# First layer norm on rows of tokens and chunk-by-chunk mixing in an eight-core RWKV block with ternary output layer

**Profiler page.** One profiled execution on the slowest core, in us unless ns is written; L12 is line 12 of the kernel. 1 busy time (PEld: TensorE's weight loads), 2 busy tenths in 40 slices (PEclk: granted clock), 3 DMA queues, 4 the chain that ended last, 5 costly groups with the idle time before them and its releaser, 6 DMA issues.

```text
span 1071.9 us, 19076 instructions; the slowest of 8 cores (1061.1 to 1072.1 us)
## 1 busy us (share of the span) xinstructions
PE 977.7 (91%) x6342; PEld 643.0 (60%) x6342; DVE 608.6 (57%) x903; ACT 401.1 (37%) x737; POOL 143.9 (13%) x230
## 2 busy tenths in 40 slices
PE   5969899979999899999998899999999997799990
PEld 3546566646666566656665566666666664566660
DVE  5888893110115421356898867133555648777897
ACT  4787682424431111012325564311111123565331
POOL 2100001100000002000134634201111200000000
PEclk9989899989999899999999899999999998899995
DMA  9931519999997748993798028998998912200123
GB/s 218 173 86 41 83 28 175 220 211 231 228 203 170 169 93 187 167 288 116 176 192 163 1 75 176 235 233 175 228 194 207 183 32 64 75 1 27 80 86 126
DMA packets 44302, 155.86 MB, mean 145 GB/s; under 512 B 4912, under 2 KB 9136, under 8 KB 44208
## 3 DMA queue, kind: packets, MB, share of 16 engines
q0 software_dynamic: 19872, 74.52, 40.7%
q1 hardware_dynamic: 19152, 54.76, 17.1%
q10 hardware_dynamic: 5184, 25.36, 6.6%
HBM read 195.40 MB, written 21.10 MB: 202 GB/s over the span
## 4 chain that ended last, share of the span: by engine, by line
PE 59%; DMA 15%; DVE 10%; issue 9%; ACT 5%; SPq 1%; DVEq 1%; ACTq 0%; POOL 0%; POOLq 0%
PE ps L563 56%; DMA ffst<-wt_ffn 8%; DMA wsl<-wt_o 3%; DMA zb<-xB 3%; ACT aT L631 2%; DVE x4b L867 1%; DVE X L867 1%; DVE S L928 1%; DMA wts<-w_t 1%; DVE S L925 1%; DVE x4a L867 1%; ACT Xh L720 1%; SPq L327 1%; PE ps L502 1%; PE ps L507 1%
## 5 line engine op out<-in xcount | busy, mean ns | idle before, releaser
L563 PE MATMUL ps<-M,wsl 128*128 128x342 bf16 (+1 forms) x2304 | 347.2, 313 | 27.1 <-POOL M L439 9.4
L563 PEld LDWEIGHTS ps<-M,wsl 128*128 128x128 bf16 x2304 | 228.0, 99 | 146.2 <-issue 33.3
L563 PE MATMUL ps<-mb,wsl 128*128 128x342 bf16 (+2 forms) x1536 | 227.5, 310 | 7.4 <-DVE mb L981 5.0
L563 PE MATMUL ps<-Xh,wsl 128*128 128x342 bf16 (+1 forms) x1536 | 223.6, 308 | 0.0
L563 PEld LDWEIGHTS ps<-mb,wsl 128*128 128x128 bf16 x1536 | 149.9, 98 | 85.1 <-issue 9.3
L563 PEld LDWEIGHTS ps<-Xh,wsl 128*128 128x128 bf16 x1536 | 149.7, 97 | 74.2 <-issue 0.8
L896 DVE TENSOR_TENSOR tmp<-ps,gates 128x342 f32<-128x342 f32 (+1 forms) x48 | 24.6, 512 | 192.7 <-PE ps L563 98.0
L563 PE MATMUL ps<-Xh,w 128*128 128x342 bf16 (+1 forms) x768 | 112.9, 310 | 0.0
L563 PEld LDWEIGHTS ps<-Xh,w 128*128 128x128 fp8e4 x768 | 75.6, 98 | 37.6 <-issue 1.0
L991 DVE TENSOR_TENSOR tmp<-ps,r_t 128x342 f32<-128x342 f32 (+1 forms) x48 | 24.5, 511 | 113.4 <-PE ps L563 113.4
L665 ACT ACTIVATE r_t<-ps 128x342 f32<-128x342 f32 (+1 forms) x48 | 21.9, 456 | 150.0 <-PE ps L563 143.5
(11 more groups left out here) (109 smaller groups left out, 862.3 us busy)
## 6 DMA issues: line engine op xcount, KB each, us to landing
ffst<-wt_ffn SPq DMA_DIRECT2D x64, 512.0 KB, 11.3
wsl<-wt_r POOLq DMA_DIRECT2D x18, 512.0 KB, 10.8
wsl<-wt_k POOLq DMA_DIRECT2D x18, 512.0 KB, 11.5
wsl<-wt_v POOLq DMA_DIRECT2D x18, 512.0 KB, 11.2
X<-xB ACTq DMA_DIRECT2D x12, 688.0 KB, 11.3
x1s<-X ACTq DMA_DIRECT2D x12, 688.0 KB, 10.1
wsl<-wt_o POOLq DMA_DIRECT2D x16, 512.0 KB, 20.5
wsl<-wt_ck POOLq DMA_DIRECT2D x16, 512.0 KB, 17.2
```

Source lines behind the costliest of these rows:

```text
L563: mm = e.matmul(bank(key)[:, lo:W], lhs[:, k, :], rhs, start=(k == 0), stop=(k == CH - 1))
```

**Starting point.**

| quantity | value |
|---|---|
| time, median of 3 runs | 1075.02 us (1074.51 to 1075.51) |
| profiled execution, its own time | 1073.62 us |
| span of the profiled core, core 3 | 1071.9 us on the page (1072.1 us in the trace) |
| PE busy | 977.7 us (91%) |
| DVE, ACT, POOL busy | 608.6, 401.1, 143.9 us |
| mean granted clock, die 0 and die 1 | 0.966 and 0.964 |
| DMA, mean over the span | 145 GB/s |

**Reference program.**

```python
h  = layernorm(x) * ln1_g + ln1_b
hp = h shifted by one token (zero at the start)
xr, xk, xv = (mu * h + (1 - mu) * hp for mu in (mu_r, mu_k, mu_v))
r = sigmoid(xr @ Wr.T); k = xk @ Wk.T; v = xv @ Wv.T
ek = exp(u + k); wkv = ek * v / (ek + 1e-8)
x1 = x + (r * wkv) @ Wout.T
# second norm, mixing and two-layer gated FFN (cr, ck, cv) on x1, residuals, norm
# then y = layernorm(x3 + x3 @ (ternary(W) * scale).T + bias)
```

**Modification.** The first norm moves to rows of tokens. Each block is loaded as three overlapping groups of 128 tokens (rows 0, 128 and 215) by 2048 features. Block 0 takes its mean and variance from bn_stats on VectorE; blocks 1 and 2 from two ScalarE passes with accumulation. ScalarE normalises two row groups and VectorE the third. TensorE then transposes the rows chunk by chunk into PSUM ("lift", three f32 transposes of 128x128 for one chunk), ScalarE applies gain and bias while it copies the chunk out, GpSimd subtracts neighbouring tokens once, and VectorE makes the three mixed operands of the chunk from this difference. The matmuls with ones for the first norm go. The first six weights (slices 0 and 1 of r, k, v) are multiplied chunk by chunk, with lags, as the chunks are mixed, then slices 2 and 3, for one block after another. Twelve weights stay resident for this, none is loaded twice (48 loads), and the remaining slices follow in the order of before.

The diff, with the hunks for renamed semaphores, changed addresses and deleted helper functions left out:

```diff
@@ -17,8 +17,11 @@
 W = 342
 T = 3 * W
 XP = 344
-HEAD = 5
-EARLY = 9
+HEAD = 4
+EARLY = 12
+ROWS = (0, 128, 215)
+FIRST = 6
+LAG = (0, 0, 0, 0, 1, 3)
 TAIL = 4
 FF1 = 12
 LAST = 13
@@ -34,13 +37,9 @@
 
 
 def unit_order():
-    order = [(w, s, b) for b in range(2) for w in "rkv" for s in range(3)]
-    order += [(w, s, b) for s in (3, 4) for w in "rkv" for b in range(2)]
-    order += [(w, s, 2) for w in "rkv" for s in (2, 3, 4)]
+    order = [(w, s, b) for b in range(3) for s in range(HEAD) for w in "rkv"]
     for s in range(HEAD, LAST):
         order += [(w, s, b) for w in "rkv" for b in range(3)]
-        if s < HEAD + 2:
-            order += [(w, s - HEAD, 2) for w in "rkv"]
     order += [(w, s, b) for w in "rkv" for s in range(LAST, SL) for b in range(3)]
     order += [("o", s, b) for b in range(3) for s in range(SL)]
     order += [("ck", s, b) for b in range(3) for s in range(SL)]
...
-    rkv = [7, 8, 9, 10, 11, 12, 13, 16, 17, 7, 10, 13, 8, 11, 16]
-    rkv += [(9, 7, 8, 12, 10, 11, 13)[i % 7] for i in range(39)]
-    freed = rkv[47:54]
+    rkv = [7, 8, 9, 10, 11, 12, 13, 16, 17, 18, 19, 20] + [7 + i % 7 for i in range(36)]
+    freed = rkv[41:48]
     by_o = freed[:4] + list(range(7)) + freed[4:] + [14, 15]
     ring4 = [j for j in by_o if 8 <= j <= 14]
...
@@ -145,6 +141,7 @@
 def build_program():
     nc = bass.Bass("TRN2", target_bir_lowering=False)
 
+    xr = nc.dram_tensor("xr", [T + 1, D], F32, kind="ExternalInput").ap()
     xB = nc.dram_tensor("xB", [3, 128, CH, XP], F32, kind="ExternalInput").ap()
...
     M = at("M", [128, 3, 3, CH, XP], BF16, 33024)
-    za = at("za", [128, CH, XP], F32, 10816)
-    zb = [at(f"zb{j}", [128, 8, XP], F32, 33024 + 11008 * (3 * j + 2)) for j in range(2)]
+    rows = [[at(f"rows{b}_{t}", [128, D], F32,
+                33024 + 11008 * (3 * t + 2) if b == 1 else 8224 + 8192 * t) for t in range(3)]
+            for b in range(2)]
...
@@ -319,12 +320,19 @@
     def sync_prog(e):
         e.dma_start(out=vec[:, :, :], in_=vec_d).then_inc(s_vec, 16)
 
-        for n in range(3):
-            if n == 2:
-                e.wait_ge(s_l1, 48)
-                e.wait_ge(s_zs1, 1)
-            for g in range(8):
-                e.dma_start(out=xz(n, 2 * g, 2), in_=xB[n, :, 2 * g:2 * g + 2, :]).then_inc(s_x[n][g], 16)
+        for t in range(3):
+            for h in range(2):
+                e.dma_start(out=row(0, t)[:, 1024 * h:1024 * h + 1024],
+                            in_=xr[ROWS[t]:ROWS[t] + 128, 1024 * h:1024 * h + 1024]).then_inc(s_xr0[t][h], 16)
+        for b in (1, 2):
+            if b == 1:
+                e.wait_ge(s_w[SLOT[3]], 16)
+            else:
+                e.wait_ge(s_lift, 16)
+                e.wait_ge(s_w[SLOT[8]], 16)
+            for t in range(3):
+                r0 = W * b + ROWS[t]
+                e.dma_start(out=row(b, t), in_=xr[r0:r0 + 128, :]).then_inc(s_xr[b][t], 16)
 
...
+        e.memset(ident[:, :], 0.0).then_inc(s_id, 1)
+        e.wait_ge(s_id, 1)
+        e.affine_select(out=ident[:, :], in_=ident[:, :], pattern=[[-1, 128]], compare_op=ALU.not_equal,
+                        fill=1.0, base=0, channel_multiplier=1).then_inc(s_id, 1)
...
-        e.wait_ge(s_x[0][4], 16)
-        for i in range(EARLY):
...
+        e.tensor_sub(c2["nb"][:, :, :], b_bc, c2["mub"][:, :, :]).then_inc(s_con, 1)
+        e.wait_ge(s_xr0[1][1], 16)
+        for i in range(FIRST):
             load(i)
-        e.wait_ge(s_con, 8)
-        e.wait_ge(s_z, 8)
-        e.tensor_copy(zs1[:, :, :], za[:, :, 2:4]).then_inc(s_zs1, 1)
+        for b in range(3):
+            lo = lo_of("r", b)
+            for c in range(CH):
+                i = CH * b + c
+                e.wait_ge(s_y1, i + 1)
+                if b == 0:
+                    e.tensor_scalar(aT[:, i % 4, 2:3], aT[:, i % 4, 2:3], vec[:, V_MASK, 0:1], None,
+                                    ALU.mult).then_inc(s_mk, 1)
+                    e.wait_ge(s_mk, c + 1)
+                if i >= 2:
+                    wait_mixed(e, i - 2)
+                e.tensor_sub(dif[:, i % 2, lo:W], aT[:, i % 4, lo + 1:343],
+                             aT[:, i % 4, lo:W]).then_inc(s_dif, 1)
+                if b == 0 and c >= 4 and FIRST + c - 4 < EARLY:
+                    load(FIRST + c - 4)
...
+        def lift(b, c):
+            i = CH * b + c
+            if c == 0:
+                e.wait_ge(s_za, 2 * (b + 1))
+                e.wait_ge(s_zd, b + 1)
+            if i >= 2:
+                e.wait_ge(s_y1, i - 1)
+            for t in range(3):
+                tr = e.transpose(ps[6 + i % 2][:, ROWS[t]:ROWS[t] + 128],
+                                 row(b, t)[:, 128 * c:128 * c + 128], ident[:, :])
+            tr.then_inc(s_lift, 1)
...
+        def unit_begin(w, s, b):
             key = (w, s, b)
             u = U[key]
             if u >= 6:
                 e.wait_ge(s_ea if ORDER[u - 6][0] in ON_ACT else s_ed, EV[ORDER[u - 6]])
             li = LOAD[load_key(w, s, b)]
             e.wait_ge(s_w[SLOT[li]], LANDED[li])
...
+        def unit_part(w, s, b, ks):
+            key = (w, s, b)
+            li = LOAD[load_key(w, s, b)]
...
+            for k in ks:
+                if first and w in ("r", "k", "v"):
+                    i = CH * b + k
+                    if w == "r":
+                        e.wait_ge(s_mixr, i + 1)
+                    elif w == "k":
+                        e.wait_ge(s_mixk, i + 1)
+                    else:
+                        e.wait_ge(s_mixv, i + 1)
...
 
         e.wait_ge(s_ones, 1)
-        ln1_stats_folded()
-        ln1_stats(1)
-        for i, key in enumerate(ORDER):
+        e.wait_ge(s_id, 2)
+        lift(0, 0)
+        lift(0, 1)
+        for b in range(3):
+            for step in range(CH + max(LAG)):
+                c = step + (8 if b else 2)
+                if c < CH:
+                    lift(b, c)
+                for (w, s), lag in zip([(w, s) for s in range(2) for w in "rkv"], LAG):
+                    k = step - lag
+                    if k == 0:
+                        unit_begin(w, s, b)
+                    if 0 <= k < CH:
+                        unit_part(w, s, b, [k])
+            for j, (w, s) in enumerate((w, s) for s in range(2, HEAD) for w in "rkv"):
+                unit_begin(w, s, b)
+                for h in range(2):
+                    if b < 2 and j >= 2:
+                        lift(b + 1, 2 * j + h - 4)
+                    unit_part(w, s, b, range(8 * h, 8 * h + 8))
+        for key in ORDER[9 * HEAD:]:
             unit(*key)
-            if i == EARLY - 1:
-                ln1_stats(2)
             if key == ("r", 10, 0):
                 e.wait_ge(s_abt, 1)
-                e.wait_ge(s_ab, 3)
+                e.wait_ge(s_y1, 48)
                 e.matmul(ps[P_SUM][:, 0:1], ones[:, :], absacc1[:, :],
                          start=True, stop=True).then_inc(s_thm, 1)
             if key == ("o", 3, 1):
...
+        def rsqrt1(b, t0, t1):
+            m = 1 + t0 if b == 0 else 3 + b
+            src = mv[:, t0, 1:2] if b == 0 else var[:, b, :]
+            e.wait_ge(*((s_mv, t1) if b == 0 else (s_var1, b)))
+            e.activation(rstd[:, b, t0:t1], src, AF.Ln, bias=_f32(EPS_LN)).then_inc(s_ln1, 1)
+            e.wait_ge(s_ln1, m)
+            e.activation(rstd[:, b, t0:t1], rstd[:, b, t0:t1], AF.Exp, bias=_f32(0.0),
+                         scale=_f32(-0.5)).then_inc(s_rs1, 1)
+
+        def sums1(b, t):
+            q = 6 * (b - 1) + 2 * t
+            e.wait_ge(s_xr[b][t], 16)
+            if q:
+                e.wait_ge(s_sum, q)
+            e.activation(junk[:, :], row(b, t), AF.Copy, scale=_f32(1.0 / D),
+                         accum_out=mean[:, b, t:t + 1]).then_inc(s_sum, 1)
+            e.wait_ge(s_sum, q + 1)
+            e.activation(junk[:, :], row(b, t), AF.Square, scale=_f32(D ** -0.5),
+                         accum_out=var[:, b, t:t + 1]).then_inc(s_sum, 1)
+
+        def z1(b, t):
+            e.wait_ge(s_nmr, 1 + t if b == 0 else 3 + b)
+            e.activation(row(b, t), row(b, t), AF.Identity, bias=nmr[:, b, t:t + 1],
+                         scale=rstd[:, b, t:t + 1]).then_inc(s_za, 1)
+
+        def y1(b, c):
+            i = CH * b + c
+            e.wait_ge(s_lift, i + 1)
+            if i >= 4:
+                wait_mixed(e, i - 4)
+                e.wait_ge(s_dif, i - 3)
+            e.activation(aT[:, i % 4, 0:343], ps[6 + i % 2][:, 0:343], AF.Identity,
+                         bias=vec[:, V_B1, c:c + 1], scale=vec[:, V_G1, c:c + 1]).then_inc(s_y1, 1)
...
+        rsqrt1(0, 0, 1)
+        rsqrt1(0, 1, 2)
+        z1(0, 0)
+        rsqrt1(0, 2, 3)
+        z1(0, 1)
         e.wait_ge(s_vec, 16)
...
+        for b in range(3):
+            for c in range(CH):
+                y1(b, c)
+                if b < 2 and c in ((12, 14, 15) if b == 0 else (8, 10, 12)):
+                    sums1(b + 1, {12: 0, 14: 1, 15: 2}[c] if b == 0 else c // 2 - 4)
```

(173 more changed lines are left out.)

140 lines of the change are left out of this document (15 added, 125 removed).

**Predicted.** TensorE was taken to bound the stage only in parts, the rest being loading, norm and mixing. An opening 3 to 8 us shorter plus 12 to 16 us from saved loads gave about 20 us less, 1055 us; range 1038 to 1078 us.

**After the run.** Change in run time: +0.55%.

The changed kernel took 1081.59 us (median) against 1075.4 us of the kernel before in the same comparison. The ratio is 1.0055, with a 95% interval of 1.0042 to 1.0067. The forecast was 1055 us. Medians here are over all executions of a kernel, and ratios leave out those in which a die ran at a lower granted clock and took longer.

The account below looks back on a forecast made before the run.

Parts of the forecast that it names:

- The opening passes: First 576 projection matmuls: to end at 158 to 163 us instead of about 166 us, 3 to 8 us gained.
- the turns between blocks: Opening, where statistics and evictions queue on ScalarE between blocks: 10 to 15 us lost.
- a block's time: Opening: 36 us per block, 28 us matmuls plus 8 us transposes on TensorE; VectorE's multiply-adds 27 us.
- The price per multiply-add: Mixing on VectorE in the opening: 0.57 us each, 48 per block, 27 us.
- the start: Before the opening's blocks: about 40 us until six weights and the first rows are there.
- The six saved loads: Behind the opening: six fewer weight loads at 3.1 us, 18 us, of which 12 to 16 us come back.
- The way to the other side: Opening's transpose-ScalarE-GpSimd-VectorE chain: 0.7 us more per chunk, 34 us over 48 chunks, about 1088 us; slower: chance 0.15.

Follow-up runs that it names:

- the one that was 13 us late at 180 us: Changed kernel with the subtraction made by VectorE instead of GpSimd, same result: 1076.56 us, ratio 0.9992 to the kernel before.
- the one that was 4 us early: Changed kernel with GpSimd's subtraction left out, so M holds wrong values: 1060.04 us, ratio 0.9845 to the kernel before.

**Why the prediction was wrong.**

The prediction was 1055 us, 20 us faster; the kernel took 1081.6 us, 6 us slower.

**The main cause.** The opening passes of the r, k and v projections got longer: in the mean of the cores they were 12 us late, where the prediction had them 3 to 8 us early. Behind them 8 us came back, and 4 us of delay remained in the mean, 9 us on the slowest core. What made the opening long is GpSimd's subtraction of neighbouring tokens, to which the prediction's sum gave no time. With the subtraction left out the opening was 16 us shorter and ended at 164 us, next to the 158 to 163 us of the forecast, and the kernel took 1060.0 us, 0.9845 of the kernel before, with the turns between blocks left as they were. The subtraction costs in two ways. In block 0 VectorE waits 0.7 us per chunk for the difference. In blocks 1 and 2 the two engines run side by side and slow each other: 18 multiply-adds took 11.3 us with the subtraction and 8.8 us without. With the subtraction made but not waited for, the 18 took 11.3 us again, those of block 0 became slower too (2.05 instead of 1.56 us for three), and the opening was only 4 us shorter. So about 12 of the 16 us stay when only the wait goes. With the subtraction made on VectorE the opening ended at 181 us, so it has to be paid for there as well.

**The step that failed: a block's time.** The prediction took 36 us per block, TensorE's 28 us of matmuls and 8 us of transposes, with VectorE's 27 us hidden behind it. A block took 48 us (mixing of block 1 starts at 83.4 us and that of block 2 at 131.7 us): 33 us of mixing, then a pause of 15 us. The two add up instead of overlapping, because the mixing of a block starts only after the turn. The 33 us are 16 chunks at 1.89 us and two evictions; without GpSimd's subtraction a chunk took 1.47 us. The block's whole mixing then took 25.5 us in block 2, but 30.9 us in block 1, where VectorE waited 5 us for ScalarE's statistics, so a block still took 44 us. The price per multiply-add was read from a stage in which GpSimd was nearly idle (busy 4.3 of the 80 us from 80 to 160 us), and was used for one in which GpSimd was busy 28.3 us of the same 80. The kernel before in that stretch (length, then busy time of PE, PEld, DVE, ACT and POOL, granted clock, DMA share, GB/s):

```profile
80.00:160.00 80.00, 76.00 (x448) 49.35 (x447) 69.33 (x124) 61.14 (x108) 4.32 (x8) 0.98 0.30 50
```

**The turns, mis-sized.** The prediction put 10 to 15 us in all on the turns between blocks. Mixing stood still for 15 to 16 us at each of two, 31 us in all. An order that cut the second pause to 5 us and the first to 12 us ended the opening only 2 us sooner, since the work went into the pass of block 1, which took 45 us instead of 33 us. The turns are not what the 16 us above measure, as without the subtraction they still took 16 and 13 us. The forecast's end was nearly met without the subtraction only because the longer turns were in part made up by a start 5 us earlier than assumed. The clock had a part in the turns: at 0.50 (1.2 GHz) the 32 matmuls that follow the first turn took 7.0 us instead of 4.6 us, and those after the second 6.5 us. It fell inside the passes too (0.50 from 100 to 105 us, 0.53 from 150 to 155 us on the slowest core), and what that cost was not isolated.

**Nearly right: the start.** About 40 us was given for six weights and the first rows; the chain of waits leaves the weight loads at the fifth of them, which had landed at 35.2 us. The transposes were put at 0.17 us each and took 28.4 / 144 = 0.20 us of TensorE.

**The six saved loads, mis-sized.** 12 to 16 us were expected back behind the opening; 8 us came, the delay shrinking from 12 us at 180 us to 3.7 us at the last projection matmul. The reason is in the stretch before. In the kernel before, 8 of its 54 weight loads were issued between 100 and 160 us; in the changed one all twelve resident weights were issued by 52 us and none followed until block 2 gave slots back, so the DMA share was 0.00 from 80 to 160 us (0.30 before). The changed kernel by stretch (columns as above):

```profile
80.00:160.00 80.00, 65.16 (x410) 45.69 (x409) 63.54 (x105) 43.23 (x61) 28.30 (x31) 0.87 0.00 1
160.00:240.00 80.00, 71.70 (x464) 46.48 (x463) 14.34 (x28) 23.70 (x47) 7.93 (x14) 0.94 0.87 186
```

At 160 us the kernel before had 54 - 17 = 37 weight loads left and the changed one 48 - 12 = 36. The saving is one load in the stretch where transfers bind, not six. At the forecast's own 3.1 us per load that is less than the 8 us that came. Six variants of the changed kernel got 7 to 11 us back as well, all measured against the kernel before: the one that was 13 us late at 180 us got 10 us, the one that was 4 us early got 9 us. So it isn't only a late kernel catching up; where the rest comes from was not isolated. Starting the absolute sums one slice later only moved the loss from 200 us to 240 us and beyond, and the projections ended at the same 440 us, which fits a stretch bound by how much it must transfer and not by when.

**The way to the other side** that the prediction named was a chain of transpose, ScalarE, GpSimd and VectorE that takes 0.7 us more per chunk and ends at 1088 us. The place was right. The extra was some 0.5 us per chunk in block 0 (2.28 against 1.80 us), which is the wait in the chain, and 0.42 us at full pace in blocks 1 and 2, which is slower operations and not the chain's length. It was given too little weight: the chance of a slower kernel was put at 0.15.

**Which operations slow down.** In the changed kernel the multiply-add with two inputs in SBUF goes from 0.56 us to as much as 1.07 us, and the product of two SBUF tiles in the v eviction from 0.52 to 0.74 us, while the product with one input in PSUM stays at 0.50 us although the subtraction overlaps it. The Trainium skill, in "SBUF — State Buffer", section "Who interferes with whom", says that a VectorE instruction with two SBUF inputs contends with a GpSimd instruction that reads SBUF; by that rule, these traces agree.

**What to carry to other kernels.**

An operation moved to GpSimd was hardly taken off VectorE where both read SBUF at the same time: here an operation of 0.51 us handed over saved VectorE 0.18 us per chunk, so price the operations of both engines from a stretch in which both are busy. Before counting on saved transfers, count how many loads are left when the stretch begins in which transfers bind: weights kept resident save loads, but their slots also stop the loads that would have run ahead. And where one engine's work for the next block starts only after evictions of this one, a block costs the sum of the parts and not the longest of them.

**What was not expected of the hardware.**

The slowing is mutual and partial. GpSimd's subtraction took 0.76 us with VectorE idle and 0.96 us beside its multiply-adds, while each difference cost VectorE 1.89 - 1.47 = 0.42 us at full pace, about half of the subtraction's own length. It needs no result handed from one to the other: with the subtraction made but its result not read, VectorE lost the same 0.42 us per chunk. And taking away only the wait for the other engine can gain little: in block 0 it turned 0.45 us of waiting per chunk into 0.49 us of slower operations.
